# Two small layer-norm operations moved from VectorE to GpSimd

**Profile.** The page is one execution under the profiler, slowest core; times in us unless marked ns, Lnnn a source line. Parts: engine busy times, 40 slices in busy tenths (PEclk is TensorE's granted clock), DMA queues, the critical chain, the costliest instruction groups (busy, mean ns, idle before and its releaser), DMA issues.

```text
span 232.3 us, 5143 instructions; the slowest of 8 cores (231.0 to 232.3 us)
## 1 busy us (share of the span) xinstructions
PE 216.0 (93%) x1389; PEld 135.4 (58%) x1389; DVE 187.8 (81%) x432; ACT 182.4 (79%) x321; POOL 63.0 (27%) x79
## 2 busy tenths in 40 slices
PE   6999999999989898999999999999999999999930
PEld 6866666666655533444444477765454767788720
DVE  2479999999999899999998595569887866867782
ACT  2499999999987799999999466278978778787552
POOL 3486767585840100000000059400000000000241
PEclk9999999999999999999999999999999999999995
DMA  5972754569300000000000000000000000000013
GB/s 104 265 201 58 254 145 134 137 136 306 146 3 3 0 0 0 1 1 3 0 0 0 0 1 3 0 3 0 0 3 3 0 3 0 1 4 0 0 51 137
DMA packets 6796, 12.22 MB, mean 53 GB/s; under 512 B 880, under 2 KB 2032, under 8 KB 6640
## 3 DMA queue, kind: packets, MB, share of 16 engines
q1 hardware_dynamic: 6624, 11.82, 18.0%
q10 hardware_dynamic: 144, 0.07, 0.1%
HBM read 10.83 MB, written 1.05 MB: 51 GB/s over the span
## 4 chain that ended last, share of the span: by engine, by line
PE 53%; ACT 19%; issue 12%; DVE 9%; POOL 2%; DMA 1%; ACTq 0%; DVEq 0%; POOLq 0%
PE ps L721 9%; ACT store L978 9%; PE ps L883 9%; PE ps L851 5%; ACT agg L970 5%; PE ps L842 4%; PE ps L843 4%; DVE chan_st L1199 3%; ACT store L1006 2%; PE ps L738 2%; PE ps L742 2%; PE ps L737 2%; PE ps L780 2%; PE ps L787 2%; PE ps L808 2%
## 5 line engine op out<-in xcount | busy, mean ns | idle before, releaser
L1057 ACT ACTIVATE store<-ps,gate_bias 128x256 f32<-128x256 f32 (+2 forms) x78 | 40.0, 562 | 8.9 <-PE ps L851 3.9
L1199 DVE BATCH_NORM_STATS2 chan_st<-store 128x6 f32<-128x512 f32 x63 | 40.3, 677 | 0.0
L978 ACT ACTIVATE store<-ps 128x512 f32<-128x512 f32 x64 | 36.7, 600 | 2.9 <-DVE chan_st L1199 1.2
L1006 ACT ACTIVATE store<-store,bn_shift,bn_scale 128x1024 f32<-128x1024 f32 (+1 forms) x33 | 36.8, 1187 | 1.6 <-DVE bn_shift L1188 1.6
L634 POOL TENSOR_TENSOR half_ring<-x_ring,half_ring 128x512 f16<-128x512 f32 x28 | 32.4, 1167 | 16.0 <-ACT half_ring L983 15.9
L721 PE MATMUL ps<-store,w_rows 128*128 128x512 f32 x64 | 30.5, 598 | 1.6 <-ACT store L1006 0.8
L609 POOL TENSOR_TENSOR ln_rstd<-ln_var,minus_half 128x4 f32<-128x4 f32 x7 | 7.2, 1023 | 78.2 <-DVE ln_minus_mean L1316 78.0
L843 PE MATMUL ps<-store,lstm 128*128 128x256 f16 (+5 forms) x102 | 24.9, 283 | 0.0
L696 PE MATMUL ps<-agg,w 128*128 128x512 f16 x64 | 24.2, 379 | 0.7 <-DVE agg L1130 0.6
L842 PE MATMUL ps<-store,lstm 128*128 128x256 f16 (+5 forms) x102 | 24.6, 283 | 0.0
L1130 DVE TENSOR_TENSOR agg<-ps,agg 128x512 f16<-128x512 f32 x32 | 21.7, 677 | 3.5 <-ACT agg L970 3.2
(11 more groups left out here) (158 smaller groups left out, 437.9 us busy)
## 6 DMA issues: line engine op xcount, KB each, us to landing
x_ring<-x_nbd SPq DMA_DIRECT2D x28, 256.0 KB, 3.9
rows<-x_nbd SPq DMA_DIRECT2D x4, 256.0 KB, 8.1
lstm_rows<-wih_t SPq DMA_DIRECT2D x1, 1024.0 KB, 10.1
lstm_rows<-whh_t SPq DMA_DIRECT2D x1, 768.0 KB, 11.3
out<-rows SPq DMA_DIRECT2D x3, 256.0 KB, 2.6
w_rows<-w_t SPq DMA_DIRECT2D x2, 128.0 KB, 4.7
out<-rows SPq DMA_DIRECT2D x2, 128.0 KB, 2.6
wg_sb<-wg SPq DMA_DIRECT2D x2, 64.0 KB, 3.7
```

The lines of the kernel that those rows point to most:

```text
L978: nc.scalar.activation(store[:, h, c * BANK:(c + 1) * BANK], ps[:, CH_BANKS[c % CH_RING][h], :], ACT.Copy).then_inc(chan_stored, 1)
L1006: nc.scalar.activation(hidden, hidden, ACT.Relu, bias=bn_shift[:, h:h + 1], scale=bn_scale[:, h:h + 1])\
L1057: nc.scalar.activation(unit_act(n, gate), ps[:, u.banks[j], 0:u.cols], ACT.Tanh if gate == G else ACT.Sigmoid, bias=gate_bias[:, row:row + ...
L1199: nc.vector.bn_stats(chan_st[:, h, c, :], stored).then_inc(chan_stats, 1)
```

**Timings so far.**

| what | value |
|---|---|
| time, median of 3 runs | 234.46 us (234.08 to 234.97) |
| the profiled execution's own time | 233.84 us |
| its span in the profile, slowest core (all: 231.0 to 232.3) | 232.3 us |
| busy share of PE / DVE / ACT / POOL | 93% / 81% / 79% / 27% |
| L1314 DVE `ln_var`, 7 times | 170 ns each |
| L609 POOL `ln_rstd` of four columns, 7 times | 1007 ns each |
| L612 POOL `ln_offset` of four columns, 7 times | 198 ns each |
| L653 POOL `ln_rstd` of two columns, 2 times | 695 ns each |
| first and last start of L609 | 135.2 and 224.8 us |

**Task.**

```python
def _layernorm(x, axis=-1, eps=1e-05):
    m = jnp.mean(x, axis=axis, keepdims=True)
    v = jnp.var(x, axis=axis, keepdims=True)
    return (x - m) / jnp.sqrt(v + eps)

x = _layernorm(x + _L0_gnn_ref(x, adj, ...))    # layer 0
x = _layernorm(x + _L1_gnn_ref(x, adj, ...))    # layer 1
```

**Modification.** The addition of epsilon and the negation of the mean, for seven of the eight groups, are issued by GpSimd ahead of its power, as tensor-tensor operations against two constant tiles that GpSimd fills at the start. The last group's additions, by pair, stay on VectorE and get a semaphore of their own.

```diff
+        eps_columns = sb("eps_columns", [P, CB])
+        minus_one = sb("minus_one", [P, CB])
...
             nc.gpsimd.memset(minus_half[:], -0.5).then_inc(zeros_set, 1)
+            nc.gpsimd.memset(eps_columns[:], EPS).then_inc(columns_set, 1)
+            nc.gpsimd.memset(minus_one[:], -1.0).then_inc(columns_set, 1)
+            pool.wait_ge(columns_set, 2)
             pool.wait_ge(zeros_set, 5)
...
                 cols = slice(g * CB, (g + 1) * CB)
+                pool.wait_ge(ln_moments, CB * (n + 1))
+                nc.gpsimd.tensor_tensor(ln_var[:, layer, cols], ln_mv[:, layer, cols, 1], eps_columns[:], ALU.add)\
+                    .then_inc(ln_var_done, 1)
+                nc.gpsimd.tensor_tensor(ln_minus_mean[:, layer, cols], ln_mv[:, layer, cols, 0], minus_one[:],
+                                        ALU.mult).then_inc(ln_var_done, 1)
                 pool.wait_ge(ln_var_done, 2 * (n + 1))
...
-                cols = slice(g * CB, (g + 1) * CB)
-                dve.wait_ge(ln_moments, CB * (n + 1))
-                nc.vector.tensor_scalar(ln_var[:, layer, cols], ln_mv[:, layer, cols, 1], EPS, None, ALU.add)\
-                    .then_inc(ln_var_done, 1)
-                nc.vector.tensor_scalar(ln_minus_mean[:, layer, cols], ln_mv[:, layer, cols, 0], -1.0, None,
-                                        ALU.mult).then_inc(ln_var_done, 1)
...
-                                        EPS, None, ALU.add).then_inc(ln_var_done, 1)
+                                        EPS, None, ALU.add).then_inc(last_var_done, 1)
```

More of the change, by code:

```diff
@@ L72 @@
 OUTPUT_WEIGHTS_AT = (16, 19, 22, 25)
-LAST_VARS, LAST_RSTDS = 2 * (2 * GROUPS - 1), 2 * GROUPS - 1
+LAST_RSTDS = 2 * GROUPS - 1
 SCALED_BY_DVE = ((0, 2), (1, GROUPS - 1))
@@ L408, in build_program @@
         x_lo_done = sem("x_lo_done")
+        last_var_done = sem("last_var_done")
+        columns_set = sem("columns_set")
         out_prep, graph_prep = sem("out_prep"), sem("graph_prep")
@@ L651, in _ @@
             for pair in range(2):
-                pool.wait_ge(ln_var_done, LAST_VARS + pair + 1)
+                pool.wait_ge(last_var_done, pair + 1)
                 nc.gpsimd.tensor_tensor(last_pair(ln_rstd, pair), last_pair(ln_var, pair), minus_half[:, 0:CB // 2],
```

**Effect.** The edit hardly moved the run time (+0.29%).

The changed kernel takes 234.87 us (median, 233.47 to 235.93) against 234.16 us (233.37 to 235.25) for the kernel before in the same 20 rounds: a ratio of 1.0029, 95% interval 1.0015 to 1.0043, that is 0.35 to 1.0 us slower. The forecast was 1.5 us slower (235.96 against 234.46 us).

A forecast was written before the change was run, and what follows sets the result against it. The prediction took GpSimd to set the pace in the two layer norms. It added 0.65 us from layer 0 and 0.85 us from layer 1 to 234.46 us, giving 235.96, about 236.0 us, range 235.1 to 236.9.

The forecast's parts named there:

- the saving on VectorE: Layer norms: about 0.16 us per group taken from VectorE, which is ahead of GpSimd, so it mostly buys nothing.
- TensorE's second group of layer 0 is held up: Layer 0: the second group's late power makes TensorE's second group about 0.65 us late; later groups are needed later.
- a cycle grows from 1.42 to 1.97 us: GpSimd, both layer norms: two more operations of about 0.20 us and one wait of about 0.14 us per group.
- For layer 1: Second group's power about 0.2 us late, third's about 0.8 us; with last pair powers queued, 0.85 us at the end.
- a nearly full TensorE carries layer 0's delay to the end: After layer 0's layer norm: TensorE is nearly full, so the 0.65 us delay is carried to the end.
- The two constants at the start: Start of the kernel: the two added constants are worth 0 to 0.1 us.
- Its likeliest way there: Not slower, 234.6 us: overlapping GpSimd operations (cycle gains some 0.2 us), LSTM waits swallow layer 0's delay, VectorE's freed time helps.

**Why the prediction was wrong in size and right in direction.**

Main cause of the measured outcome: in both layer norms GpSimd's chain of one group after the other sets the pace, and the two operations moved onto it lengthen its cycle from 1.42 to 1.80 us. A cycle is the time from one group's power (GpSimd raising the variances to -0.5) to the next. The kernel became 0.7 us slower (234.87 against 234.16 us), and 0.46 us of it are seen at the start of VectorE's last scaling of rows, counted from TensorE's first transposition of the first layer norm, as all delays here are. With only layer 1's operations moved the last scaling came 0.30 us late. With only layer 0's moved TensorE's second group came 0.36 us late, of which 0.15 us were left when the LSTM units had ended. With four more such operations per group the cycle was 2.40 us and the kernel took 237.73 us against 233.95 us. The delays that the two layers add grew by 1.20 and 1.17 us beyond the full change, which is twice the further growth of a cycle (0.60 us).

That the saving on VectorE buys nothing by its length: right. VectorE waited for GpSimd in both kernels ahead of its last scaling, 0.47 us before and 0.81 us after. That TensorE's second group of layer 0 is held up and the groups after it add nothing: right, its delay stayed at 0.36 us up to about 172 us, though GpSimd's third and fourth powers were 0.73 and 1.10 us late.

That a cycle grows from 1.42 to 1.97 us: the first step that failed. The term was two operations of 0.20 us and one wait of 0.14 us. GpSimd starts a small operation 0.15 us after the one ahead, though each lasts 0.20 us. And the wait was not all new: before, the power started 0.27 us after the 0.20 us offset ahead of it, and it now starts 0.34 us after the last small operation. The prediction's own parts of the old cycle (1.01, 0.14 and 0.20 us) add up to 1.35 us, and the 0.07 us that they lack are in that place. So the two and their wait cost 0.38 us, not 0.54 us. The Trainium skill bears on the operations' overlap, GPSIMD Engine Reference, section Instruction dispatch: completion gates what waits on an instruction's semaphore but does not hold back the next instruction of that engine. The trace agrees: 0.15 us between two starts without a wait, 0.34 us from the second small operation to the power that waits for it.

The sizes that hang on this term shrank with it. For TensorE's second group in layer 0 the prediction had 0.2 us for the first group, 0.54 us and some 0.1 us of slack, 0.65 us in all; it was 0.36 us, from 0.15, 0.38 and 0.17 us. For layer 1 it had 0.2 us for the second group and 0.55 us less a little slack for the third. That is at most 0.75 us, but 0.8 and then 0.85 us were written down, so some 0.1 us have no source. Layer 1 by itself adds 0.51 us, 0.14 us at the second group and 0.37 us at the third. This was measured with the full change and VectorE issuing its two operations as well, into tiles that nothing reads, so that its list of instructions had its old length (the last scaling 0.89 us late, 0.38 us of it brought along from layer 0).

That a nearly full TensorE carries layer 0's delay to the end: the second step that failed, though not for lack of being full. VectorE stops for about 0.1 to 0.4 us at fixed places of its instruction list. Counted in the records of the trace, one for each operation and each wait, they are 128 apart. The change took 21 records out of that list, and two of the stops, at about 172 and 203 us, moved from operations that TensorE waited for to others. That gave back 0.05 and 0.16 us. A third moved off the moments of layer 1's second group, which then took 0.37 instead of 0.60 us, and the end lost 0.2 us less. With VectorE's list kept at its old length by those unread operations nothing came back: 0.38 instead of 0.14 us of delay behind 203 us, and 0.89 instead of 0.46 us at the last scaling. In the other direction, five waits that were already satisfied, added to the kernel before, made TensorE 0.21 us earlier.

What the Trainium skill says of the fetching of instructions, Runtime: NRT & Kernel Launch, section Instruction fetch mechanics, is the nearest mechanism: an engine's instruction memory is refilled in blocks of 256 instructions (16 KiB) while it executes, and crossing a block is "mostly hidden". Here the stops lie 128 records apart and were not hidden at those places, so the measurement decides as to size and distance. The trace goes with the mechanism but with half the block: packets of 8192 bytes on a DMA queue of the kind "instruction" start 0.62 to 0.97 us after two of these places (records 444 and 572), on every core and in every kernel. That the stops are caused by these fetches is not shown by any run.

So the forecast of 1.5 us falls into three parts. 0.46 us are seen at the last scaling. About 0.43 us were given back by the shifted stops (0.89 less 0.46). About 0.6 us were never there (1.5 less 0.89): some 0.33 us because the cycle's growth was over-sized once in each layer, some 0.1 us from the addition in layer 1, and the rest in the first delays (0.15 and 0.14 instead of 0.2 us) and the slack. The two constants at the start, priced at 0 to 0.1 us outside the sum, can't be told from the scatter of the first stage.

The measured 0.3% is a change within 0.5%, which the prediction gave a chance of 0.28. Its likeliest way there named overlapping small operations and an LSTM stage that swallows the delay, at 234.6 us. Of the two, the overlap was real but smaller (a cycle gained 0.38 us, not 0.2 us); the swallowing was real too, but not by the stage's waits.

**What to carry to other kernels.**

Before small operations are moved to an engine that is idle on average, look at the distance between its starts where it matters: GpSimd, 27% busy over the span, was the pace setter in both stretches concerned, and each small operation there costs one start-to-start distance in every group, not its duration and not nothing. Price a serial chain by start-to-start distances and its waits for its own results, apart. And differences of 0.2 us in a list of several hundred instructions may come from where fixed stops of an engine fall. To see what an edit does by itself, keep the list's length with operations that nobody reads.

**What was not expected of the hardware.**

VectorE follows one record by the next about 0.1 to 0.4 us later than elsewhere at records 444, 572, 700 and 828 of its list in the trace (waits included), 128 apart, whatever instructions stand there: at 700 this was a wait in front of a critical multiplication in the kernel before (0.22 us) and the harmless second operation of a pair in the changed one (0.42 us). Because of this, work added to a list can make a kernel earlier: five satisfied waits moved TensorE forward by 0.21 us. In all 56 traces of a core, a packet of 8192 bytes on an "instruction" DMA queue starts 0.62 to 0.97 us after record 444 and after record 572.

GpSimd's operations on four columns take 0.20 us each but start 0.15 us apart; six of them in a row started 0.15 us apart as well.
